# Linear attention and feed-forward layer: carried state beside the scores, full-width state product, and an altered start and pj order

## The edit

- The output product of a chunk is split. `carried` (QG times SB) runs right after the scores, and `outs` (AT times V) stays where it was. Each accumulates into the same banks; the start flag is now set for the first 65 columns of a bank, the stop flag for the last.
- `state` makes four matmuls of 128 columns of K2 by 130 of V, into two banks, instead of eight of 64 by 65 into one. VectorE picks the halves that are wanted with two additions of 64 partitions instead of one of 128.
- Chunks 4 to 7 are normalised on ScalarE (they were on GpSimd). The loads of x chunks 4 to 7 wait for all of wv; before, 4 and 5 waited for the first half of wk and 6 and 7 for the first half of wv.
- The four q groups of superblock 1 run in halves before stage 1, the first halves behind the second g group of superblock 0. In stage 1 a step has only k, v and g.
- The first two output tiles do pj tiles 0 to 27 each, and then 28 to 31 each.

```diff
+    GORDER = ([(0, kind, i) for kind in KINDS for i in range(4)]
+              + [(1, "q", i) for i in range(4)]
+              + [(1, kind, i) for i in range(4) for kind in "kvg"]
+              + [(s, kind, i) for s in range(2, NS) for i in range(4) for kind in KINDS])
...
-        return (a_xn0, c + 1) if c < 4 else (g_xn, c - 3)
+        return (a_xn0, c + 1) if c < 8 else (g_xn, c - 7)
...
-        def outs(c):
+        def carried(c):
 
             for p_ in range(4):
                 for r_ in range(2):
                     q0, q1 = r_ * DKH, (r_ + 1) * DKH
-                    e.matmul(bank[6 + r_][:, p_ * 65:(p_ + 1) * 65],
-                             QG[c % 2][q0:q1, p_ * P:(p_ + 1) * P],
-                             SB[q0:q1, p_ * 65:(p_ + 1) * 65],
-                             start=True, stop=False, tile_position=(q0, 0))
+                    m = e.matmul(bank[6 + r_][:, p_ * 65:(p_ + 1) * 65],
+                                 QG[c % 2][q0:q1, p_ * P:(p_ + 1) * P],
+                                 SB[q0:q1, p_ * 65:(p_ + 1) * 65],
+                                 start=p_ == 0, stop=False, tile_position=(q0, 0))
+            m.then_inc(p_ca, 1)
+
+        def outs(c):
+
+            for p_ in range(4):
                 for r_ in range(2):
                     h = 2 * p_ + r_
                     m = e.matmul(bank[6 + r_][:, p_ * 65:(p_ + 1) * 65],
                                  AT[c % 2][:, r_ * FH + p_ * P:r_ * FH + (p_ + 1) * P],
-                                 V65[c % 8][:, h * 65:(h + 1) * 65], start=False, stop=True)
+                                 V65[c % 8][:, h * 65:(h + 1) * 65], start=False,
+                                 stop=p_ == 3)
             m.then_inc(p_o, 1)
 
         def state(c):
 
             for p_ in range(4):
-                for r_ in range(2):
-                    q0, h = r_ * DKH, 2 * p_ + r_
-                    m = e.matmul(bank[6][q0:q0 + DKH, p_ * 65:(p_ + 1) * 65],
-                                 K2[c % 2][:, h * DKH:(h + 1) * DKH],
-                                 V65[c % 8][:, h * 65:(h + 1) * 65],
-                                 start=True, stop=True, tile_position=(0, q0))
+                lo = p_ % 2 * 130
+                m = e.matmul(bank[6 + p_ // 2][:, lo:lo + 130],
+                             K2[c % 2][:, p_ * P:(p_ + 1) * P],
+                             V65[c % 8][:, p_ * 130:(p_ + 1) * 130], start=True, stop=True)
             m.then_inc(p_st, 1)
...
+            if i == 0:
+                xt(4)
+            elif i == 1:
+                e.wait_ge(v_xr, 5)
+                xt(5)
+                e.wait_ge(v_xr, 6)
+                for j in range(4):
+                    bank_free(gnum(1, "q", j))
+                    qkg(1, "q", j, 0, 2 * CH)
+        xt(6)
+        e.wait_ge(v_xr, 7)
+        xt(7)
+        e.wait_ge(v_xr, 8)
+        for j in range(4):
+            qkg(1, "q", j, 2 * CH, SW)
...
                 scores(ca)
...
+                e.wait_ge(g_qg, ca + 1)
+                e.wait_ge(v_sb, 2 * ca + 1)
+                carried(ca)
+                if s > 1:
+                    group("k")
+                    nextx()
+                group("v")
+                if s == 1:
+                    nextx()
...
+                if n == 0:
+
+                    wom(0)
+                    wom(1)
+                    pjs(0, 0, 28)
+                    pjs(1, 0, 28)
+                    pjs(0, 28)
+                    pjs(1, 28)
...
         vcopy(0, 3)
+        xnorm0(4)
         gate(0, 0)
+        xnorm0(5)
         gate(0, 1)
-        if NCH > 8:
-            lnsum(8)
+        xnorm0(6)
         gate(0, 2)
-        if NCH > 8:
-            lnsq(8)
+        xnorm0(7)
         gate(0, 3)
...
         def sbd(c):
             e.wait_ge(g_sd, c + 1)
-            e.tensor_tensor(out=SB[:], in0=bank[6][:, 0:260], in1=SD[:], op=ALU.add
-                            )._wait_ge(p_st, c + 1).then_inc(v_sb, 1)
+            for r_ in range(2):
+                q0, q1 = r_ * DKH, (r_ + 1) * DKH
+                new = two[1][q0:q1, :].rearrange("p (b x) -> p b x", b=2)[
+                    :, :, 0:260].rearrange("p b (j x) -> p b j x", x=130)[
+                    :, :, :, r_ * 65:(r_ + 1) * 65]
+                e.tensor_tensor(out=quads(SB[q0:q1, :]), in0=new, in1=quads(SD[q0:q1, :]),
+                                op=ALU.add)._wait_ge(p_st, c + 1).then_inc(v_sb, 1)
...
-        e.wait_ge(d_wt["wk"][0], 16)
-        xload(4)
-        xload(5)
         xstore(0)
-        e.wait_ge(d_wt["wv"][0], 16)
-        xload(6)
-        xload(7)
+        e.wait_ge(d_wt["wv"][1], 16)
+        for c in range(4, 8):
+            xload(c)
```

More of the change, by code:

```diff
@@ L154, in build_program @@
     d_out = [sem(f"d_out{i}") for i in range(3)]
-    p_xt, p_kt, p_sc, p_g, p_o, p_st, p_yt, p_lg = [
-        sem("p_" + n) for n in ("xt", "kt", "sc", "g", "o", "st", "yt", "lg")]
+    p_xt, p_kt, p_sc, p_ca, p_g, p_o, p_st, p_yt, p_lg = [
+        sem("p_" + n) for n in ("xt", "kt", "sc", "ca", "g", "o", "st", "yt", "lg")]
     v_bn, v_xr, v_k2, v_at, v_qf, v_kf, v_dn, v_rc, v_yn, v_sb, v_yb, v_su, v_nl = [
@@ L162, in build_program @@
         sem("a_" + n) for n in ("xn0", "sum", "sq", "rl", "ex", "v", "th", "su", "tb")]
-    g_mean, g_var, g_rstd, g_nmr, g_xn, g_qg, g_sd, g_su = [
-        sem("g_" + n) for n in ("mean", "var", "rstd", "nmr", "xn", "qg", "sd", "su")]
+    g_ve, g_rs, g_nm, g_mean, g_var, g_rstd, g_xn, g_qg, g_sd, g_su = [
+        sem("g_" + n) for n in ("ve", "rs", "nm", "mean", "var", "rstd", "xn", "qg", "sd", "su")]
     p_fc, p_pj, p_wo = [sem("p_" + n) for n in ("fc", "pj", "wo")]
@@ L180, in build_program @@
     KINDS = "qkvg"
-    def gnum(s, kind, i):
[L184 to L189, removed]
+    NE = 20
+    GORDER = ([(0, kind, i) for kind in KINDS for i in range(4)]
+              + [(1, "q", i) for i in range(4)]
+              + [(1, kind, i) for i in range(4) for kind in "kvg"]
+              + [(s, kind, i) for s in range(2, NS) for i in range(4) for kind in KINDS])
+    GNUM = {key: n for n, key in enumerate(GORDER)}
+    PORDER = [key for key in GORDER if key[1] in "qk"]
+    PNUM = {key: n for n, key in enumerate(PORDER)}
+    def gnum(s, kind, i):
+        return GNUM[s, kind, i]
     def gbank(g):
-        return (0, 1, 2, 4, 5, 6, 7)[g % 7] if g < 16 else (g - 16) % 3
+        return (0, 1, 2, 4, 5, 6, 7)[g % 7] if g < NE else (g - NE) % 3
     def gprev(g):
@@ L202, in evac @@
     def evac(g):
-        s, kind, i = gkind(g)
+        s, kind, i = GORDER[g]
         return {"q": v_qf, "k": v_kf, "v": a_v, "g": a_th}[kind], 4 * s + i + 1
     def pnum(s, kind, i):
-        k = KINDS.index(kind)
-        return 8 * s + (4 * k + i if s == 0 else 2 * i + k)
+        return PNUM[s, kind, i]
     def pdone(n):
-        s, o = n // 8, n % 8
-        kind, i = (KINDS[o // 4], o % 4) if s == 0 else (KINDS[o % 2], o // 2)
+        s, kind, i = PORDER[n]
         return {"q": v_qf, "k": v_kf}[kind], 4 * s + i + 1
     def xn_ready(c):
-        return (a_xn0, c + 1) if c < 4 else (g_xn, c - 3)
+        return (a_xn0, c + 1) if c < 8 else (g_xn, c - 7)
     def fbank(f):
@@ L326, in fcs, with pjs @@
             m.then_inc(p_fc, 1)
-        def pjs(n):
+        def pjs(n, lo=0, hi=NFT):
             s, t, d = n // 8, n % 8 // 2, n % 2
[L331 to L337, removed]
+            if lo == 0:
+                if n >= 3:
+                    e.wait_ge(v_ac, 5 * (n - 3) + 5)
+                elif n == 0:
+                    e.wait_ge(v_yb, NCH)
+                else:
+                    e.wait_ge(v_at, NCH)
+            for ft in range(lo, hi):
                 if n % 8 == 0 and ft in (0, 16):
@@ L345, in pjs @@
                              start=ft == 0, stop=ft == NFT - 1)
-            m.then_inc(p_pj, 1)
+            if hi == NFT:
+                m.then_inc(p_pj, 1)
         def wom(n):
@@ L352, in wom @@
                 e.wait_ge(d_wt["wo"][1], 16)
-                e.wait_ge(v_sb, NCH + 1)
+                e.wait_ge(v_sb, 2 * NCH + 1)
             if n % 8 == 0:
@@ L375, in pe_program @@
             qkg(0, "q", i, 0, 2 * CH)
+            if i == 1:
+                xt(2)
             if i == 2:
-                xt(2)
-        e.wait_ge(v_xr, 3)
-        xt(3)
+                e.wait_ge(v_xr, 3)
+                xt(3)
         e.wait_ge(v_xr, 4)
@@ L389, in pe_program @@
             qkg(0, "k", i)
-        xt(4)
         for i in range(4):
@@ L409, in pe_program, with group, nextx @@
                 ca, cx = 4 * (s - 1) + i, 4 * (s + 1) + i
[L410 to L416, removed]
+                def group(kind):
+                    if s < NS:
+                        bank_free(gnum(s, kind, i))
+                        if kind == "v":
+                            vgroup(s, i)
+                        else:
+                            qkg(s, kind, i)
+                    else:
+                        fcs(4 * i + KINDS.index(kind))
```

(127 more changed lines are left out.)

9 lines of the change are left out of this document (removed).

## What the kernel has to compute

```python
xn = layernorm(x)                                  # x: (8, 4096, 1024), eps 1e-5
q, k = elu(xn @ W_Q.T) + 1, elu(xn @ W_K.T) + 1    # 8 heads of 64
v = xn @ W_V.T
# per token t, per head, gamma = sigmoid(decay_log):
S = gamma * S + outer(k_t, v_t);  z = gamma * z + k_t
y_t = (q_t @ S) / (sum(z * q_t) + 1e-6)
s = (y * sigmoid(xn @ W_g.T + b_g)) @ W_O.T
h = square(relu(xn @ W_fc.T))                      # 4096 wide
m = h @ W_proj.T
# five steps: mem = 0.9*mem + m - (mem > 1);  spk = mem > 1
out = x + s * silu(mean(spk over the five steps))
```

## Where the time went without the edit

| | us |
|---|---|
| time, median of 3 runs | 1298.48 (lowest 1297.47) |
| profiled execution, its time | 1299.81 |
| its span on the slowest core | 1298.2 (all cores 1290.6 to 1298.2) |
| TensorE busy | 1262.6 (97%) |
| VectorE busy | 684.1 (53%) |
| ScalarE busy | 374.8 (29%) |
| GpSimd busy | 233.0 (18%) |
| chain that ended last | TensorE 94%, DMA 3%, GpSimd 1%, VectorE 1% |

### Its profile

The page is one execution under the profiler, slowest core; times in us unless marked ns, Lnnn a source line. Parts: engine busy times, 40 slices in busy tenths (PEclk is TensorE's granted clock), DMA queues, the critical chain, the costliest instruction groups (busy, mean ns, idle before and its releaser), DMA issues.

```text
span 1298.2 us, 18656 instructions; the slowest of 8 cores (1290.6 to 1298.2 us)
## 1 busy us (share of the span) xinstructions
PE 1262.6 (97%) x6946; PEld 594.8 (46%) x6946; DVE 684.1 (53%) x1066; ACT 374.8 (29%) x638; POOL 233.0 (18%) x296
## 2 busy tenths in 40 slices
PE   5799999999999999999999999999999999999996
PEld 3355555554444444444444444444444444444443
DVE  3465565565653653565365446535543664464365
ACT  4565565553321023003201310230132023103200
POOL 3644444431310110010011001001100110010011
PEclk9899999999999999999999999999999999999998
DMA  9878777702675220221122012202201220121011
GB/s 178 204 142 154 148 159 153 144 21 79 98 137 106 67 64 2 66 66 49 33 62 69 17 49 66 65 9 74 77 21 34 67 64 17 66 65 49 1 52 55
DMA packets 40891, 98.87 MB, mean 76 GB/s; under 512 B 4321, under 2 KB 12642, under 8 KB 38754
## 3 DMA queue, kind: packets, MB, share of 16 engines
q1 hardware_dynamic: 34320, 75.64, 20.1%
q0 software_dynamic: 6336, 22.02, 12.5%
q10 hardware_dynamic: 146, 0.00, 0.0%
HBM read 90.31 MB, written 29.36 MB: 92 GB/s over the span
## 4 chain that ended last, share of the span: by engine, by line
PE 94%; DMA 3%; POOL 1%; DVE 1%; issue 0%; ACT 0%; SPq 0%; DVEq 0%; POOLq 0%
PE pb L324 34%; PE pb L342 34%; PE pb L246 11%; PE pb L360 4%; PE pb L259 4%; DMA XB<-x_tok 2%; PE pb L290 2%; PE pb L284 1%; PE pb L233 1%; DMA wv_sb<-wv 1%; PE pb L274 1%; PE pb L308 1%; DMA pj_sb<-pj 1%; PE pb L300 1%; POOL XN L827 1%; PE pb L266 1%
## 5 line engine op out<-in xcount | busy, mean ns | idle before, releaser
L342 PE MATMUL pb<-pj_sb,HF 128*128 128x512 bf16 x2048 | 454.2, 380 | 2.5 <-DMA pj_sb<-pj 2.5
L324 PE MATMUL pb<-XRF,fc_sb 128*128 128x512 bf16 x1792 | 387.9, 379 | 0.0
L342 PEld LDWEIGHTS pb<-pj_sb,HF 128*128 128x128 bf16 x2048 | 200.7, 98 | 245.6 <-issue 5.1
L672 DVE TENSOR_TENSOR HF<-RL,pb 128x512 bf16<-128x512 bf16 x256 | 176.0, 688 | 231.3 <-ACT RL L529 231.3
L324 PEld LDWEIGHTS pb<-XRF,fc_sb 128*128 128x128 bf16 x1792 | 175.3, 98 | 211.4
L529 ACT ACTIVATE RL<-pb 128x512 bf16<-128x512 f32 x256 | 153.0, 598 | 325.4 <-PE pb L324 311.7
L934 POOL TENSOR_TENSOR OT<-OT,XO 128x512 f32<-128x512 f32 x63 | 79.6, 1264 | 806.6 <-DVE OT L702 806.6
L687 DVE SCALAR_TENSOR_TENSOR AC<-pb,AC 128x512 bf16<-128x512 f32 x256 | 176.8, 690 | 7.8
L534 ACT ACTIVATE TG<-AC 128x512 bf16<-128x512 bf16 x64 | 40.3, 630 | 439.6 <-DVE AC L687 439.6
L683 DVE TENSOR_SCALAR AC<-pb 128x512 bf16<-128x512 f32 x64 | 44.3, 692 | 162.3 <-PE pb L342 162.3
L360 PE MATMUL pb<-wo_sb,YBF 128*128 128x512 bf16 x256 | 65.5, 379 | 0.0
(11 more groups left out here) (87 smaller groups left out, 925.1 us busy)
## 6 DMA issues: line engine op xcount, KB each, us to landing
XB<-x_tok SPq DMA_DIRECT2D x32, 512.0 KB, 5.6
XO<-x_tok SPq DMA_DIRECT2D x64, 256.0 KB, 3.6
out<-OT SPq DMA_DIRECT2D x64, 256.0 KB, 3.4
fc_sb<-fc POOLq DMA_DIRECT2D x16, 512.0 KB, 8.1
pj_sb<-pj POOLq DMA_DIRECT2D x16, 512.0 KB, 12.1
XRF<-xr_s SPq DMA_DIRECT2D x7, 1024.0 KB, 5.2
xr_s<-XRB SPq DMA_DIRECT2D x4, 1024.0 KB, 8.5
xr_s<-XRA SPq DMA_DIRECT2D x4, 1024.0 KB, 7.1
```

The lines of the kernel that those rows point to most:

```text
L324: m = e.matmul(fbank(f), fc[:, (ft * 8 + dk) * P:(ft * 8 + dk + 1) * P], xr[:, dk * SW:(dk + 1) * SW], start=dk == 0, stop=dk == 7)
L342: m = e.matmul(bank[3 + n % 3], HF[:, ft * SW + t * CH:ft * SW + (t + 1) * CH], pj[:, ft * D + d * FH:ft * D + (d + 1) * FH], start=ft == ...
L672: e.tensor_tensor(out=HF[:, ft * SW:(ft + 1) * SW], in0=RL[f % 2][:], in1=fbank(f), op=ALU.mult)._wait_ge(a_rf, f + 1).then_inc(v_h, 1)
```

## Measured

Run time went down by 1.5%.

The kernel after takes 1279.05 us, median of four runs (lowest 1277.85), against 1298.49 us before: ratio 0.985, 95% interval 0.9827 to 0.9872. The profiled execution took 1278.07 us; its cores span 1274.7 to 1276.5 us.

What follows compares the result with a forecast made beforehand. The prediction took TensorE to set the end, busy 97% of the span, so only its own work and gaps count. Savings of 8.6 + 6 + 3 = 17.6 us took 1298.5 to 1281 us, range 1272 to 1290.

Steps and rivals of the forecast that it cites:

- the carried product beside the scores: Attention steps: eight carried matmuls behind the scores, 0.85 instead of 1.12 us, near 0.27 a chunk, 8.6 us over 32 chunks.
- the wide state product: State product of each chunk: half the instructions but the same columns, so it gains nothing.
- The start gains 6 us: Start: waits of 7.1 us for GpSimd's normalised chunks and 2.8 us of clock; of about 10 us, 6 credited.
- ScalarE as the risk: Start: ScalarE gets four more normalisations of 1.24 us each, and the first transpose behind the gates waits for them.
- The clock that was to be won back: Start: granted clock drops to 0.72 between 40 and 50 us, worth 2.8 us at full speed.
- The tail gains 3 us: First two output products: holding back four pj tiles each removes the 2.5 us DMA wait, with perhaps 1 us of clock.
- The clock dip after the wait: Tail: perhaps 1 us of clock regained along with the 2.5 us wait for pj.
- The named way to a slower end: Each chunk: carried product waits some 0.7 us for the state addition, 22 us against 17.6, ending at 1303 us.

## Review

### Why the time was right, and its parts were not

The forecast was 1281 us and the kernel took 1279.05. That the two agree is luck. The forecast added three savings: 8.6 us from the carried product beside the scores, 6 at the start and 3 in the tail, 17.6 in all; the wide state product it put at nothing. The first was too small by a factor of three (0.84 x 32 = 27 us), the next two had the wrong sign, and the state product was worth over 3 us. The errors cancelled: 29.3 us of the steps and 0.9 of the first one, less 6.2 at the start, less 2.3 in the tail, is 21.7 us between the profiled spans (19.4 between the median times).

**Main cause.** The gain comes from fewer changes of tile shape on TensorE: between matmuls of full height (128 rows of the array) and half height (64), and between full and half width. A step, the work of one chunk of 128 tokens, had twelve such changes and has two, and fell from 9.81 to 8.855 us. With the half-height and full-height matmuls of the output product interleaved again and the rest of the change kept, a step took 9.69 us and the kernel 1304.8, slower than the kernel before on that chip (1296.1). In the kernel before, making the half-height matmuls full-height, in the same order and number, lowered its step to 9.08 us and its time from 1296.1 on the same chip to 1273.7 (a probe: the product then mixes the two heads of a pair). Each change costs 0.09 to 0.11 us.

- *The carried product beside the scores, 0.27 us a chunk, 8.6 us in all: right in kind, mis-sized.* The forecast saw that the carried and the AT matmuls change height all the time, but it put the full-height half at 0.55 us for eight matmuls in a row and the carried half at 0.3. In a row the full-height eight take 0.25 us, and sixteen full-height ones of the same columns 0.49; the carried eight take 0.23. So most of the 1.12 us was the price of the changes. It also looked for no price outside this stretch: the scores fell from 0.33 to 0.23 us, as no change follows them now, and the wide v group in front of the product from 1.82 to 1.73, with the next weights, of the same shape, loaded while it still runs (0.22 us ahead). The place beside the scores is worth 0.21 us of a step: with the carried matmuls late but still grouped, the step took 9.07 us.
- *The wide state product changes nothing, as the columns stay: wrong.* With it alone undone a step took 8.97 us, 0.12 more, and the 31 steps 3.3 us more. Half-width matmuls bring two changes a step, and the wide group ahead of them takes 1.82 us instead of 1.73. What the half-width matmuls would take without the changes no run shows.
- *The start gains 6 us: wrong sign.* It lost 6.2. The step that failed was that loading chunks 4 to 7 of x later only helps wv. Chunk 4 was issued at 37.2 us and its statistics began at 47.0 instead of 34.3 us, and the transpose behind the first gate group waited 4.5 us for it. The forecast named ScalarE as the risk; ScalarE was waiting too, 3.1 us, for the statistics of that chunk. With the four loads put back alone, the first state product came at 75.9 us instead of 81.6, and the kernel took 1272.2 us (1296.1 before on that chip). Even so the start only equals the old one (71.17 + 5.2 of moved groups - 0.95 = 75.4 us): the 7.1 us of waits for GpSimd's chunks were replaced by a 3.3 us wait for the q features of superblock 1, which ScalarE computes in turns with the statistics of chunk 8, and by short waits for copies. The clock that was to be won back, 2.8 us, was not: it dips three times instead of once, 5.2 us at full speed instead of 3.4. What moving the normalisation and moving the q groups are each worth was not tried.
- *The tail gains 3 us: wrong sign.* It lost 2.3. The DMA wait of 2.5 us did go, as said. The last pj tiles are wanted some 6 us later than before (28 matmuls of 0.216 us), not 12 as the forecast had it, which is still more than the wait. The step that failed was to count nothing against this. Both first output tiles now end together, and the third wo product needs the bank that VectorE frees 5.8 us after tile 0 ends (390.68 to 396.45 us); there was no second tile left to hide it, so TensorE waited 5.1 us. With the two tiles whole again that wait was gone and this stretch took 27.4 us instead of 29.9. The clock dip after the wait did not go either: it followed the new wait. And the 2.5 us stood only on the two slowest cores of the kernel before, while the 5.1 us wait stands on all eight of the kernel after, so that on most cores the tail lost about twice as much.
- *The named way to a slower end, waits for the state addition in each step,* did not appear: no such wait is among TensorE's.

### What to carry to other kernels

Count the changes of tile shape (rows and columns) in TensorE's stream, and put matmuls of one shape side by side, or make a small product full-size even if it then computes more, as the state product does here, and pick the wanted part afterwards: in these loops a change cost about as much as three short full-size matmuls. A group ahead of a change is longer than the same group elsewhere, and that shows the price in a trace. When a wait is removed by holding work back, look at what that work was hiding; and when a load is moved behind another, at who needs it first.

### What the runs showed of the hardware

- A change between full and half height costs about 0.1 us at full clock (0.091, 0.107 and 0.105 in three runs), and a change of width lengthens the group ahead by the same 0.09 us (1.82 instead of 1.73). Weights of the same shape were loaded up to 0.22 us ahead of their matmul (207.43 for 207.65 us), those of another shape 0.01 us ahead (205.57 for 205.58).
- Half-height matmuls on the two halves of the array run side by side: eight of 128 columns take 0.23 us (203.28 to 203.51), where eight full-height ones of 128 columns take 0.45 (205.47 to 205.92).
- Full-height matmuls of 65 columns follow one another in 0.031 us (eight in 0.25, sixteen in 0.49), with a weight load of 128 columns for each.
- In the kernel after the granted clock fell to 0.50, the lower of its two levels, behind the waits of 2.7, 4.5, 3.3 and 5.1 us, and each time some 1.7 us at full speed were lost, so a new wait cost more than its length: behind the 5.1 us wait in the tail, 9.11 us passed to the next wo product, where 7.77 is usual.
